# Last feed-forward stage of a perceiver: float32 matmuls replaced by three float32r products, its row norm moved into the attention stage

### What does this kernel compute?

```python
x = x + _L1_attn_ref(_layernorm(x, axis=-1), ...)   # differential attention, ends in out @ Wo.T
x = x + _L1_ffn_ref(_layernorm(x, axis=-1), gate_up_packed, gate_up_scales, down_packed, down_scales)

def _L1_ffn_ref(x, gate_up_packed, gate_up_scales, down_packed, down_scales):
    w_gu = _dequant_fp4(gate_up_packed, gate_up_scales, 128)     # 2816 x 512
    w_down = _dequant_fp4(down_packed, down_scales, 128)         # 512 x 1408
    gate_up = jnp.einsum('bsh,oh->bso', x, w_gu)
    gate, up = (gate_up[..., :1408], gate_up[..., 1408:])
    h = jax.nn.silu(gate) * up
    y = jnp.einsum('bsi,hi->bsh', h, w_down)
    return y / jnp.sqrt(jnp.mean(y * y, axis=-1, keepdims=True) + 1e-05)
```

### Which lines change?

The float32 products of the last stage become three float32r products: high part of the weight times high and low part of the activation, then low part of the weight times the high part. ScalarE rounds each decoded unit to its high part; VectorE subtracts to get the low part of the gate/up pairs, GpSimd that of the down units. h is rounded on ScalarE and its rest taken on VectorE. Decoded weights go through two raw buffers and rings of three pairs and two down units. The row norm is no longer a block of its own: its statistics, scaling, transposes and placing are done tile by tile among the projections and residual additions of attention, with the decoding of the first two pairs between them. SBUF of the attention operands is reused by the new buffers. The core of the diff:

```diff
+class RowNorm:
...
+    def take_moments(self, dve, t):
+        nc = self.k.nc
+        dve.wait_ge(self.x_added, t + 1)
+        nc.vector.bn_stats(self.stats[:, t, :], self.k.X[:, t, :]).then_inc(self.stats_done, 1)
+        dve.wait_ge(self.stats_done, t + 1)
+        nc.vector.bn_aggr(self.moments[:, t, :], self.stats[:, t, :]).then_inc(self.moments_done, 1)
+    def root(self, act, t):
+        act.wait_ge(self.moments_done, t + 1)
+        self.k.nc.scalar.activation(self.std[:, t:t + 1], self.moments[:, t, 1:2], ACT.Sqrt, bias=self.k.eps5[:, :])\
+            .then_inc(self.std_done, 1)
+    def scale(self, dve, t):
+        nc = self.k.nc
+        dve.wait_ge(self.std_done, t + 1)
+        nc.vector.reciprocal(self.rstd[:, t:t + 1], self.std[:, t:t + 1]).then_inc(self.rstd_done, 1)
+        dve.wait_ge(self.rstd_done, t + 1)
+        nc.vector.tensor_scalar(self.k.U[:, t, :], self.k.X[:, t, :], self.moments[:, t, 0:1], self.rstd[:, t:t + 1],
+                                ALU.subtract, ALU.mult).then_inc(self.normed, 1)
+    def turn(self, pe, t, bank):
+        pe.wait_ge(self.normed, t + 1)
+        for c in range(DC):
+            mm = self.k.nc.tensor.transpose(self.k.ps[:, bank, c * P:(c + 1) * P], self.k.U[:, t, c * P:(c + 1) * P],
+                                            self.k.ident[:, :])
+        mm.then_inc(self.turned, 1)
+    def place(self, act, t, bank):
+        act.wait_ge(self.turned, t + 1)
+        out = self.parts[0] if self.parts else self.k.UT
+        self.k.nc.scalar.copy(out[:, :, t * P:(t + 1) * P], self.k.ps[:, bank, :].rearrange("p (c n) -> p c n", n=P))\
+            .then_inc(self.placed, 1)
+    def place_rest(self, dve, t, bank):
+        dve.wait_ge(self.placed, t + 1)
+        cols = slice(t * P, (t + 1) * P)
+        self.k.nc.vector.tensor_tensor(self.parts[1][:, :, cols], self.k.ps[:, bank, :].rearrange("p (c n) -> p c n", n=P),
+                                       self.parts[0][:, :, cols].bitcast(F32), ALU.subtract).then_inc(self.rest_placed, 1)
...
+        row_norm = RowNorm(k, ctx, "n6_", x_added, (weights.UH, weights.UL))
...
@@ -2393,8 +2463,12 @@
             pe.wait_ge(weighted, BATCH * DC)
             project(0)
             spread_norm(1)
-            for t in range(1, TILES):
+            project(1)
+            for t in range(2, TILES):
                 project(t)
+                row_norm.turn(pe, t - 2, 4 + t - 2)
+            for t in range(TILES - 2, TILES):
+                row_norm.turn(pe, t, 4 + t)
...
             for c in range(DC):
                 square(1, c)
             root(1)
+            for t in range(TILES):
+                row_norm.root(act, t)
+                if t:
+                    row_norm.place(act, t - 1, 4 + t - 1)
+            row_norm.place(act, TILES - 1, 4 + TILES - 1)
...
@@ -2518,10 +2597,20 @@
             norm(0)
             invert_norm(1)
             norm(1)
+            weights.set_shifts(dve)
             for t in range(TILES):
                 dve.wait_ge(projected, t + 1)
                 nc.vector.tensor_tensor(k.X[:, t, :], k.X[:, t, :], ps[:, t, :], ALU.add).then_inc(x_added, 1)
-            dve.wait_ge(x_added, TILES)
+                row_norm.take_moments(dve, t)
+                if t in (1, 2):
+                    weights.decode(dve, t - 1)
+                row_norm.scale(dve, t)
+                if t == 3:
+                    for done in range(2):
+                        row_norm.place_rest(dve, done, 4 + done)
+            for t in range(TILES - 2, TILES):
+                row_norm.place_rest(dve, t, 4 + t)
...
+class Fp4Weights:
...
+        self.order = []
+        for m in range(FC):
+            if m == 2:
+                self.order.append(("down", 0))
+            self.order.append(("pair", m))
+            if m >= 2 and m % 2 == 0:
+                self.order.append(("down", m // 2))
+        self.UH = k.sb(ctx, "f_UH", [P, DC, TOKENS], F32R)
+        self.UL = k.sb(ctx, "f_UL", [P, DC, TOKENS], F32R)
+        self.RAW = k.sb(ctx, "f_RAW", [P, 2, PAIR])
+        self.MAG = k.sb(ctx, "MAG", [P, 2, PAIR], mybir.dt.uint16)
+        self.SIGN = k.sb(ctx, "SIGN", [P, 2, PAIR], mybir.dt.uint16)
...
+        k = self.k
+        self.WH = k.sb(ctx, "GUH", [P, RING, PAIR], F32R)
+        self.WL = k.sb(ctx, "GUL", [P, RING, PAIR], F32R)
+        self.DH = k.sb(ctx, "DNH", [P, 2, PAIR], F32R)
+        self.DL = k.sb(ctx, "DNL", [P, 2, PAIR], F32R)
...
+    def wait_low(self, eng, u):
+        for i, kind in enumerate(("pair", "down")):
+            count = sum(k == kind for k, _ in self.order[:u + 1])
+            if count:
+                eng.wait_ge(self.low_cut[i], count)
+    def decode(self, dve, u):
+        nc = self.k.nc
+        packed, (kind, c), n = self.packed, self.order[u], self.width(u)
+        if kind == "pair":
+            words, scales = packed.words[:, c, :], packed.scales[:, c, :]
+        else:
+            cols = slice(2 * c * D, 2 * c * D + n)
+            words, scales = packed.down_words[:, cols], packed.down_scales[:, cols]
+        if u == 0:
+            dve.wait_ge(packed.loaded, 16)
+            dve.wait_ge(packed.scales_loaded, 16)
+        if (kind, c) == ("down", 0):
+            dve.wait_ge(packed.down_loaded, 16)
+            dve.wait_ge(packed.down_scales_loaded, 16)
+        mag, sign = self.MAG[:, u % 2, 0:n], self.SIGN[:, u % 2, 0:n]
+        nc.vector.tensor_scalar(mag, words, self.shift[:, :], 0x0E00, ALU.logical_shift_left, ALU.bitwise_and)\
+            .then_inc(self.magnitude_taken, 1)
+        nc.vector.tensor_scalar(sign, words, self.sign_shift[:, :], 0x8000, ALU.logical_shift_left, ALU.bitwise_and)\
+            .then_inc(self.sign_taken, 1)
+        dve.wait_ge(self.magnitude_taken, u + 1)
+        dve.wait_ge(self.sign_taken, u + 1)
+        nc.vector.tensor_tensor(mag, mag, sign, ALU.bitwise_or).then_inc(self.joined, 1)
+        dve.wait_ge(self.joined, u + 1)
+        if u >= 2:
+            self.wait_low(dve, u - 2)
+        nc.vector.scalar_tensor_tensor(self.RAW[:, u % 2, 0:n], mag.bitcast(mybir.dt.float16), 16384.0, scales,
+                                       ALU.mult, ALU.mult).then_inc(self.decoded, 1)
+    def cut_high(self, act, u):
+        act.wait_ge(self.decoded, u + 1)
+        self.k.nc.scalar.copy(self.parts_of(u)[0], self.RAW[:, u % 2, 0:self.width(u)]).then_inc(self.high_cut, 1)
+    def cut_low(self, eng, vector, u):
+        high, low = self.parts_of(u)
+        eng.wait_ge(self.high_cut, u + 1)
+        vector.tensor_tensor(low, self.RAW[:, u % 2, 0:self.width(u)], high.bitcast(F32), ALU.subtract)\
+            .then_inc(self.low_cut[self.order[u][0] == "down"], 1)
...
@@ -2640,24 +2797,38 @@
                 sp.dma_start(out[t // QT, (t % QT) * P:(t % QT + 1) * P, :], k.X[:, t, :]).then_inc(stored, 16)
             sp.wait_ge(stored, 16 * TILES)
+        @block.gpsimd
+        def _(pool):
+            for u in sorted(set(down_unit)):
+                weights.cut_low(pool, nc.gpsimd, u)
         @block.vector
         def _(dve):
             def gate(m):
                 dve.wait_ge(gated, m + 1)
                 dve.wait_ge(up_ready, m + 1)
-                nc.vector.tensor_tensor(HT[:, m, :], SG[:, m % 2, :], ps[:, 2 * (m % 2) + 1, :], ALU.mult)\
+                nc.vector.tensor_tensor(H[:, m % 2, :], SG[:, m % 2, :], ps[:, 2 * (m % 2) + 1, :], ALU.mult)\
                     .then_inc(h_done, 1)
-            decode_pair(dve, 1)
-            dve.wait_ge(packed.down_loaded, 16)
-            dve.wait_ge(packed.down_scales_loaded, 16)
-            decode_down(dve, 0)
+            def lower(m):
+                dve.wait_ge(h_high, m + 1)
+                if m >= RING:
+                    dve.wait_ge(down_used, m - RING + 1)
+                nc.vector.tensor_tensor(HL[:, m % RING, :], H[:, m % 2, :], HH[:, m % RING, :].bitcast(F32),
+                                        ALU.subtract).then_inc(h_low, 1)
+            for m in range(2):
+                weights.cut_low(dve, nc.vector, pair_unit[m])
+            weights.decode(dve, down_unit[0])
             for m in range(FC):
+                if m + 2 < FC:
+                    weights.decode(dve, pair_unit[m + 2])
                 gate(m)
                 if m + 2 < FC:
-                    decode_pair(dve, m + 2)
+                    weights.cut_low(dve, nc.vector, pair_unit[m + 2])
+                lower(m)
                 if m % 2 == 0 and m + 2 < FC:
-                    decode_down(dve, m + 2)
+                    weights.decode(dve, down_unit[m + 2])
             for t in range(TILES):
...
@@ -2668,11 +2839,32 @@
         @block.scalar
         def _(act):
+            def cut_high(u):
+                kind, n = weights.order[u]
+                if kind == "pair" and n >= RING:
+                    act.wait_ge(up_ready, n - RING + 1)
+                if kind == "down" and n >= 2:
+                    act.wait_ge(down_used, 2 * (n - 1))
```

(149 more changed lines are left out.)

### Where does the old version spend its time?

The page is one execution under the profiler, slowest core; times in us unless marked ns, Lnnn a source line. Parts: engine busy times, 40 slices in busy tenths (PEclk is TensorE's granted clock), DMA queues, the critical chain, the costliest instruction groups (busy, mean ns, idle before and its releaser), DMA issues. The chain is left out here.

```text
span 1377.8 us, 24518 instructions
## 1 busy us (share of the span) xinstructions
PE 1180.3 (86%) x8250; PEld 671.3 (49%) x8250; DVE 872.0 (63%) x1315; ACT 576.7 (42%) x724; POOL 452.1 (33%) x247
## 2 busy tenths in 40 slices
PE   2789999899899997797888586799999698877998
PEld 1245545454455554344554233588888344643443
DVE  5967777677677762485766464666766428756432
ACT  1056767566576565254322062433554112521001
POOL 3367878687677776003600041100000300000000
PEclk9999999999999998898559788799999799998999
DMA  6765545455543111522300000555452314000000
GB/s 192 194 175 181 154 151 184 132 163 155 168 146 115 47 47 41 244 77 92 107 31 0 31 1 1 185 197 198 152 176 99 123 62 191 3 0 0 1 0 31
DMA packets 78018, 146.27 MB, mean 106 GB/s; under 512 B 10864, under 2 KB 48752, under 8 KB 72304
## 3 DMA queue, kind: packets, MB, share of 16 engines
q1 hardware_dynamic: 75568, 143.80, 32.1%
q10 hardware_dynamic: 2368, 1.31, 0.4%
HBM read 115.19 MB, written 1.05 MB: 84 GB/s over the span
## 5 line engine op out<-in xcount | busy, mean ns | idle before, releaser
L516 DVE TENSOR_REDUCE MX<-ps 128x512 f32 x448 | 293.1, 689 | 106.4 <-PE ps L671 85.5
L439 POOL TENSOR_TENSOR PS<-PR 128x1024 f32<-128x1024 f32 x128 | 302.2, 2377 | 117.5 <-ACT PR L578 117.2
L578 ACT ACTIVATE PR<-ps 128x1024 f32<-128x1024 f32 x256 | 251.7, 1023 | 136.2 <-PE ps L696 111.9
L671 PE MATMUL ps<-KST,QST 96*128 96x512 bf16 (+1 forms) x448 | 160.9, 389 | 21.5 <-issue 8.0
L696 PE MATMUL ps<-QST,KST 128*128 (+1 forms) x1024 | 160.4, 276 | 3.7 <-ACT PR L578 3.1
L709 PE MATMUL ps<-PR,V 128*32 128x256 f32 x2048 | 136.8, 385 | 0.0
L696 PEld LDWEIGHTS ps<-QST,KST 128*128 (+1 forms) x1024 | 99.0, 98 | 50.7 <-issue 7.8
L1869 ACT CAST HIGH<-RAW 128x2048 fp32r<-128x2048 f32 x31 | 59.2, 1911 | 84.3 <-PE ps L1815 48.8
L1934 DVE TENSOR_TENSOR LOW<-RAW,HIGH 128x2048 fp32r<-128x2048 f32 x31 | 71.1, 2292 | 24.0 <-ACT HIGH L1869 24.0
L709 PEld LDWEIGHTS ps<-PR,V 128*32 128x32 f32 x2048 | 54.3, 109 | 63.9 <-issue 37.9
L671 PEld LDWEIGHTS ps<-KST,QST 96*128 (+1 forms) x448 | 44.0, 98 | 83.7 <-issue 48.4
(11 more groups left out here) (361 smaller groups left out, 1995.7 us busy)
## 6 DMA issues: line engine op xcount, KB each, us to landing
KF<-in_ctx_t SPq DMA_DIRECT2D x32, 512.0 KB, 4.0
V<-in_ctx_v SPq DMA_DIRECT2D x64, 256.0 KB, 2.9
RAW<-in_mem_t SPq DMA_DIRECT2D x16, 1024.0 KB, 4.8
RAW<-in_mem SPq DMA_DIRECT2D x16, 1024.0 KB, 4.8
KST<-KHI SPq DMA_DIRECT2D x252, 64.0 KB, 2.0
ABS<-in_ternary SPq DMA_DIRECT2D x24, 512.0 KB, 4.5
KST<-KMID SPq DMA_DIRECT2D x128, 64.0 KB, 2.1
XN<-in_ternary SPq DMA_DIRECT2D x12, 512.0 KB, 3.5
```

What stands on the lines that cost most here:

```text
L439: nc.gpsimd.tensor_tensor(PS[:, i, :], PR[:, 2 * (i % 2), :], PR[:, 2 * (i % 2) + 1, :], ALU.add)\
L516: nc.vector.reduce_max(MX[:, j, q, bass.ds(2 * it + blk, 1)], ps[:, ROW_BANK[n], :], AX_X).then_inc(row_maxed, 1)
L578: nc.scalar.activation(PR[:, i % 4, :].rearrange("p (a n) -> p a n", a=2), ps[:, 2 * (i % 2):2 * (i % 2) + 2, :], ACT.Exp).then_inc(probs_ ...
L671: mm = nc.tensor.matmul(ps[:, bank, :], QST[0:SPLIT, bass.ds(g, 1), j, q * P:(q + 1) * P].rearrange("p g t -> p (g t)"), kst[0:SPLIT, j, b ...
```

### What were the times without the change?

| what | before |
|---|---|
| time, median of 3 | 1381.89 us |
| profiled execution: its time, its span | 1379.57 us, 1377.8 us |
| busy over the span: TensorE, VectorE, ScalarE, GpSimd | 86%, 63%, 42%, 33% |
| last stage, matmul instructions: gate/up, down | 176 (78.7 us busy), 88 (39.4 us busy) |
| granted clock 1230 to 1260, 1260 to 1350 us | 0.83, 1.00 |
| last matmul's end | 1372.0 us |
| one SiLU of 128x512 on ScalarE | 0.60 us |
| one gating of 128x512 on VectorE | 0.69 us |

### Did it help?

The kernel now needs 0.6% less time.

The changed kernel takes 1373.73 us (median of 7, 1370.34 to 1377.05) against 1382.64 us for the kernel before in the same rounds (7 runs): 8.9 us less, a ratio of 0.994 with a 95% interval of 0.9924 to 0.9955. It is faster, by under 1%. The forecast had that direction, but of the 16 us that were forecast 9 came.

The account below looks back on a forecast made before the run. TensorE's last-stage work falls 24 us, but VectorE's loop through ScalarE sets the pace and gives back some 6; TensorE ends near 1354.5, tail 6, span 1361, time 1365. Predicted 1366 us, range 1358 to 1375.

Parts of the forecast that it names:

- TensorE's demand falls from 113 to 89 us: Last stage: three float32r products (0.67 us) replace two float32 passes (0.86) over 132 products, 24 us less if inputs keep up.
- VectorE's loop through ScalarE paces the stage: Last stage: loop of 7.4 us, 10.3 with a down unit, 81 us over nine chunks; gives back some 6 us.
- the short round: Last stage: one turn of VectorE's loop through ScalarE without a down unit's decode, claimed at about 7.4 us.
- GpSimd beside VectorE would cost a few us and is in the range: Last stage: GpSimd cutting down units beside VectorE slows it by a few us, covered by the range.
- The fused norm gains little, first matmul near 1257 again: Head of last stage: fourth residual addition near 1251 instead of 1245.5 us, so matmuls start near 1257 again.
- The way to slower, TensorE's clock falling at its pauses: Last stage: pauses at each chunk drop TensorE's clock, matmuls at half speed for much of it, about 1395 us; slower 0.03.

Follow-up runs that it names:

- the kernel with both edits: The changed kernel with GpSimd's down-unit subtraction one decode later and ScalarE's SiLU ahead of rounding the pair two chunks ahead; 1360.67 us, ratio 0.9851 to the kernel before.

### Why the prediction had the direction and not the size

**The main cause.** The last stage's TensorE work did become about 20 us cheaper, and more than half of that was not collected, because VectorE's rounds became longer than TensorE's: 18.8 us for two chunks against 16.7. What made them so much longer is a standstill: in five rounds VectorE's scaling of a decoded pair (two SBUF operands, 1.22 us) met GpSimd's subtraction for the down weights and took 3.31 us. With GpSimd's subtraction started one decode later, and nothing else changed, the kernel took 1363.3 us instead of 1373.7: 10.4 us, or 9.3 us when each is taken against the kernel before in its own rounds. By the trace the standstills add up to 5 x (3.31 - 1.22) = 10.5 us; that they match the 10.4 so closely is in part chance. The time without them lies near the forecast of 1366 us, which had left this term out of its sum. That nearness is partly luck as well, since two terms of the sum missed in opposite directions (the next two paragraphs).

**TensorE's demand falls from 113 to 89 us (forecast): mostly right, 3 us too low.** Before, the matmuls of the last stage ran from 1257.0 to 1372.0, 115.0 us. In the run in which TensorE was busy for nearly the whole stage (GpSimd's subtraction later, and on ScalarE the SiLU ahead of the rounding of the next pair) they took 94.7 us, with 8.34 us a chunk where the forecast had 8.1. The forecast divided a stretch of an earlier stage that already had float32r products by its count of instructions, 30/134 = 0.224 us. Starts there are 0.227 apart, since a stretch also counts instructions that straddle its edges, and the gate/up matmuls of this stage are 0.234 apart. So the gain to be had was 20.3 us, not 24. Why gate/up matmuls are 0.006 us slower apiece than the down ones was not tried.

**VectorE's loop through ScalarE paces the stage (forecast): right.** The loop runs from VectorE's decode of a pair through ScalarE's rounding of it (the high cut) and the SiLU behind that in ScalarE's queue, back to VectorE's gate and subtractions. With the SiLU put ahead of that rounding on ScalarE and the standstill left in, the kernel took 1362.8 us, 11 us less (9.9 against the kernel before of the same rounds); two rounds fell from 18.8 to 16.6 us, about TensorE's own need of 16.7. The lengths were near: forecast 10.3 us with the decode of a down unit and 7.4 without, measured 9.8 and 7.0 with GpSimd out of the way. Five and four of them make 77 us where the forecast had 81. The terms of the forecast for the short round (2.93 + 1.05 + 0.60 + 0.69 + 1.2 + 0.65) add up to 7.1, not to the 7.4 that it went on with, so more than half of the difference is in that addition and not in a duration.

**GpSimd beside VectorE would cost a few us and is in the range (forecast): this step failed.** It was named, not priced, and kept out of the sum. The runs showed 2.1 us in each of five rounds, some 10 us: with the standstill a long round took 11.9 us, without it 9.8. The last stage of the kernel before had no GpSimd instruction, but the meeting could be seen coming. GpSimd starts on a down unit about 1.2 us after its decode and takes 2.4 us, thus always across VectorE's scaling of the next pair. And an earlier stage of the kernel before had shown what such a meeting costs, in the row norm's scaling of 128x512, four instructions of which the first three take about 0.54 us each:

```profile
866.39 0.55 DVE L121 TENSOR_SCALAR U<-X,n_moments,n_rstd 128x512 f32<-128x512 f32 x1
...
867.64 1.96 POOL L1776 CAST HIGH<-RAW 128x2048 fp32r<-128x2048 f32 x1 [34.56 <-DMA RAW<-in_mem_t]
867.77 2.12 DVE L121 TENSOR_SCALAR U<-X,n_moments,n_rstd 128x512 f32<-128x512 f32 x1
```

The fourth starts under a GpSimd cast, takes 2.12 us and ends 0.3 us after the cast does.

**The fused norm gains little, first matmul near 1257 again (forecast): right about the time of the first matmul, wrong about what the fusion is worth.** The first matmul came at 1256.9, where it was before. But with the row norm back in its own stage and the three products kept, it came at 1261.5 and the kernel took 1377.4 us instead of 1373.7. So the fusion is worth 4 to 5 us: it hides low parts and an additional decode that three products need ahead of the first matmul.

**The way to slower, TensorE's clock falling at its pauses (forecast 1395 us at 3%): its mechanism is there, small.** The granted clock was 0.94 in each stretch of 30 us from 1260 to 1350 us. Behind three pauses, of 2.85, 1.83 and 1.84 us, it was at its lower level (1.2 GHz) for about 3.4 us each, and matmuls started 0.43 us apart instead of 0.23; behind a pause of 1.66 us it did not fall. That takes some 5 us of TensorE's pace beside 8.4 us of pauses, together the 13.3 us by which the stage's matmuls took longer than the 94.7 us of the busy TensorE. Most of it cost nothing, as VectorE's gates wait for TensorE only in the last two chunks; there the changed kernel was 1.6 us slower than the one with GpSimd's subtraction moved. In that one the clock was 1.00 from 1266 us on. The clock followed the stall; it did not cause it.

### What carries over to other kernels?

When a cheaper product uncovers another engine, write that engine's round as a chain through all queues (here decode, rounding, SiLU, gate, two subtractions) and look for an instruction in an in-order queue that waits for new work ahead of one that older work needs: exchanging two ScalarE instructions was worth 10 to 11 us. Work given to GpSimd is not free for VectorE: instructions with an operand in PSUM kept their time beside it, those with two SBUF operands stood still, and so did a row norm's scaling that reads one SBUF tile. Draw both timelines before handing work over, and price an overlap at the rest of the GpSimd instruction. Either repair alone (GpSimd's subtraction later, or the SiLU first) brought the loop down to about TensorE's pace; both together added only 2 to 3 us more.

### What did the runs show of the hardware?

VectorE and GpSimd kept each other waiting for whole instructions. A VectorE instruction with two SBUF operands that began under a GpSimd subtraction ended 1.1 us after GpSimd did, about its own length: the scaling of 128x1024 took 3.31 instead of 1.22 us, and in the kernel with both edits the low cut of 128x1024 took 2.45 instead of 1.22 us. It holds the other way too: GpSimd's subtraction took 2.69 us where it started under VectorE's joining of two SBUF tiles, and 2.40 us where it did not (lengths of GpSimd instructions are rough in a profile). A gate of 128x512 with one operand in PSUM kept its 0.69 us under it. Two operands are not always needed: in the kernel before, a row norm's scaling of 128x512, which reads one tile and per-row numbers from SBUF, took 2.12 instead of 0.54 us under a GpSimd cast. The shifts of the decode never began under a GpSimd instruction of the last stage.

The Trainium skill says as much on its page "SBUF — State Buffer", section "SBUF: two separate sides": a pair of ports is shared as an exclusive lock for a whole instruction, and a VectorE operation with two SBUF inputs meets it against a GpSimd operation that reads SBUF. The traces here agree, with 3.31 against 1.22 us.

Back-to-back float32r matmuls of 512 columns, each with its weight load, started 0.228 us apart (down) and 0.234 us apart (gate/up) at full granted clock; a float32 product of the same size took two instructions 0.43 us apart. The Trainium skill, page "TensorE: Matmul & The Clock Gate", section "Wait — 56ns, not 53.3ns?", gives 215.7 ns for 512 columns back to back; the measured spacings of this stage are 12 to 18 ns above it, and the measurement decides.

The changed kernel's times spread over 6.7 us in 7 runs and those of the kernel with both edits over 1.6 us in 4. The first matmul of the stage also came up to 2.2 us later in one trace than in another of kernels that are alike up to there. The cause of neither was tried.
